# Four edits to a chain of four gated attentions and feed-forwards: a position read, a table's fill, an order of steps, a minimum

## The edit

Four edits stand in it. (a) In l0a `slots` is split: `spots` reads the positions right behind the masked scores, `slots_of` does the rest where `slots` was. (b) `fill_tails` goes; `ternary_ffn` gets the table and fills all of it with empty rows. (c) In l2a TensorE's context projection and positions move behind the projection of x, and VectorE's residual moves in front of the slots. (d) In l3a the minimum leaves VectorE: the centring takes it in as a second operation, and ScalarE makes the null key's exponent as Exp(-Relu(nnk - nmk0)).

```diff
 # attention16, vector
                 masked(i + 2)
                 if routing is not None:
                     router.read(dve, quad(i - 5), ps_l)
+                    router.spots(dve, quad(i - 7), ps_l)
                 summed(i - 1)
                 maximum(i + 2)
                 residual(i)
                 if routing is not None:
-                    router.slots(dve, quad(i - 7), ps_l)
+                    router.slots_of(dve, quad(i - 7), ps_l)
...
 # Router
     def slots(self, dve, q, ps):
+        self.spots(dve, q, ps)
+        self.slots_of(dve, q, ps)
+
+    def spots(self, dve, q, ps):
+        if not self.is_quad(q) or self.cap is None:
+            return
+        V, E, Q, s = self.nc.vector, self.r.experts, self.QUAD, self.s
+        dve.wait_ge(s["pos_ps"], q + 1)
+        pos = ps[:, 0:Q * E].rearrange("p (t e) -> p t e", e=E)
+        self._step(dve, V.tensor_tensor(self.over[:, :, :], pos, self.over_tokens(self.full[:, :]), ALU.is_ge))
+        V.scalar_tensor_tensor(out=self.spot[:, :, :], in0=self.over[:, :, :], scalar=NOWHERE, in1=pos, op0=ALU.mult, op1=ALU.add
+                               ).then_inc(s["pos_read"], 1)
...
 # Router.allot
         dve.wait_ge(s["total_ps"], 1)
-        dve.wait_ge(s["filled"], 4)
-        V.tensor_copy(r.tail[:, :], ps[0:1, 0:E]).then_inc(s["tail_ready"], 1)
+        dve.wait_ge(s["filled"], 2)
...
-    def fill_tails(self, sp):
-        r, s, E = self.r, self.s, self.r.experts
-        sp.wait_ge(s["filled"], 4)
-        sp.dma_start(r.rows_in[E * self.stride:E * self.stride + CHUNK, :].rearrange("(p a) d -> p a d", p=P), self.fill[:, :, :]
-                     ).then_inc(s["tails_filled"], 16)
-        sp.wait_ge(s["tail_ready"], 1)
-        for e in range(E):
-            at = sp.value_load(r.tail[0:1, e:e + 1], min_val=e * self.stride, max_val=e * self.stride + T)
-            sp.dma_start(r.rows_in[bass.ds(at, CHUNK), :].rearrange("(p a) d -> p a d", p=P), self.fill[:, :, :]).then_inc(s["tails_filled"], 16)
...
 # ternary_ffn, sync and gpsimd (FILL = 8)
             sp.dma_start(lnb[:, :], ln_b).then_inc(s["w_in"], 16)
+            sp.wait_ge(s["empty_ready"], 2)
+            count, step = 0, P * FILL
+            for first in range(0, table.shape[0], step):
+                n = min(step, table.shape[0] - first)
+                sp.dma_start(table[first:first + n, :].rearrange("(p a) d -> p a d", p=P), empty[:, 0:n // P, :]).then_inc(s["table_filled"], 16)
+                count += 1
+            sp.wait_ge(s["table_filled"], 16 * count)
...
+            pool.memset(empty[:, :, 0:D], 0.0).then_inc(s["empty_ready"], 1)
+            pool.memset(empty[:, :, D:ROW], NOWHERE).then_inc(s["empty_ready"], 1)
...
 # pair_programs, tensor and vector
             scores(i + 1)
-            project_context(i + 3)
-            router.positions(pe, i - 3, ps_l[:, 256:512])
             turn_p(i)
             turn_x(i + 2)
             values(i)
             project(i + 2)
+            project_context(i + 3)
+            router.positions(pe, i - 3, ps_l[:, 256:512])
...
+            residual(i)
             router.slots(dve, i - 3, ps_l[:, 256:512])
-            residual(i)
...
-        router.tails_filled(sp)
...
 # linear_programs, scalar and vector
+            act.wait_ge(s["above_ready"], t + 1)
             reused(act, s["nvt_ready"], t)
-            nc.scalar.activation(ek[:, I:I + H], nmk[:, :], ACT.Exp, bias=nk[:, :]).then_inc(s["ek_ready"], 1)
+            nc.scalar.activation(ek[:, I:I + H], above[:, :], ACT.Exp, scale=-1.0).then_inc(s["ek_ready"], 1)
+
+        def null_exponents(t):
+            if not is_tile(t):
+                return
+            act.wait_ge(s["mk_ready"], t + 1)
+            reused(act, s["ek_ready"], 2 * t)
+            nc.scalar.activation(above[:, :], nmk0[:, t % 2, :], ACT.Relu, bias=nnk[:, :], scale=-1.0).then_inc(s["above_ready"], 1)
...
             turned_outputs(i - 1)
+            null_exponents(k)
             key_exponents(k)
...
-            V.tensor_scalar(nmk[:, :], nmk0[:, :], nnk[:, :], None, ALU.min).then_inc(s["mk_steps"], 1)
...
-            V.tensor_tensor(kc[:, :].rearrange("p (c k) -> p c k", k=S), ps_kv[:, :].rearrange("p (c k) -> p c k", k=S),
-                            nmk[:, :].unsqueeze(2).broadcast_to([P, H, S]), ALU.add).then_inc(s["kc_ready"], 1)
+            V.scalar_tensor_tensor(out=kc[:, :].rearrange("p (c k) -> p c k", k=S), in0=nmk0[:, t % 2, :].unsqueeze(2).broadcast_to([P, H, S]),
+                                   scalar=nnk[:, :], in1=ps_kv[:, :].rearrange("p (c k) -> p c k", k=S), op0=ALU.min, op1=ALU.add
+                                   ).then_inc(s["kc_ready"], 1)
```

More of the change, by code:

```diff
@@ L22 @@
 UNROLL = 8
+FILL = 8
 CHUNK = 256
@@ L728, in __init__ @@
         self.chunk_base = ph.sb("chunk_base", [1, MAX_SLOTS // CHUNK], I32)
-        self.tail = ph.sb("tail", [1, experts], I32)
 class Router:
@@ L767, in __init__ @@
             self.more, self.line = sb("more", [P, E, NC]), sb("line", [P, NC])
-            self.fill = sb("fill", [P, CHUNK // P, ROW])
         names = ("wg_in consts step rows_ready turned_ps turned_ready lg_ps lg_read member_ready running_ready pos_ps pos_read "
                  "slots_ready scattered stats_ready gap_ready exp_ready weighed").split()
-        names += "total_ps tail_ready filled tails_filled allotted".split() if cap is None else []
+        names += "total_ps filled allotted".split() if cap is None else []
         names += "aggregated root_ready pool_step".split() if cap is not None or top == 1 else []
@@ L813, in prepare @@
         if self.cap is None:
-            pool.memset(self.fill[:, :, 0:D], 0.0).then_inc(s["filled"], 1)
-            pool.memset(self.fill[:, :, D:ROW], NOWHERE).then_inc(s["filled"], 1)
-            pool.wait_ge(s["filled"], 3)
+            pool.wait_ge(s["filled"], 1)
             pool.tensor_copy(self.starts[:, :], self.starts_i[:, :]).then_inc(s["filled"], 1)
@@ L1035, in slots, with slots_of @@
     def slots(self, dve, q, ps):
+        self.spots(dve, q, ps)
[9 more added lines that the diff above has]
+                               ).then_inc(s["pos_read"], 1)
+    def slots_of(self, dve, q, ps):
         if not self.is_quad(q):
@@ L1038, in slots @@
         V, E, Q, at, s, top = self.nc.vector, self.r.experts, self.QUAD, self.tiles(q), self.s, self.r.top
-        dve.wait_ge(s["pos_ps"], q + 1)
-        pos = ps[:, 0:Q * E].rearrange("p (t e) -> p t e", e=E)
         if self.cap is not None:
-            self._step(dve, V.tensor_tensor(self.over[:, :, :], pos, self.over_tokens(self.full[:, :]), ALU.is_ge))
-            V.scalar_tensor_tensor(out=self.spot[:, :, :], in0=self.over[:, :, :], scalar=NOWHERE, in1=pos, op0=ALU.mult, op1=ALU.add
-                                   ).then_inc(s["pos_read"], 1)
             dve.wait_ge(s["pos_read"], q + 1)
@@ L1047, in slots @@
         else:
-            spot = pos
+            dve.wait_ge(s["pos_ps"], q + 1)
+            spot = ps[:, 0:Q * E].rearrange("p (t e) -> p t e", e=E)
         chosen = V.tensor_tensor(self.chosen[:, :, :, :], self.picks[:, q % 2, :, :, :], spot.unsqueeze(1).broadcast_to([P, top, Q, E]), ALU.mult)
@@ L1586, in x_eps_of, with ternary_ffn @@
                                   ).then_inc(self.s["eps_ready"], 1)
-def ternary_ffn(nc, core, name, gate, wfcT_dram, wprojT_dram, ln_w, ln_b):
+def ternary_ffn(nc, core, name, gate, wfcT_dram, wprojT_dram, ln_w, ln_b, table):
     F = wfcT_dram.shape[1]
@@ L1611, in ternary_ffn @@
         half = ph.sb("half", [P, 1])
+        empty = ph.sb("empty", [P, FILL, ROW])
         xn = ph.sb("xn", [P, 2, D])
@@ L1855, in sync @@
         router.load(sp)
-        router.fill_tails(sp)
     def gpsimd(pool):
@@ L2073, in done @@
         router.scattered(eng)
-        router.tails_filled(eng)
     return Programs(sync, tensor, scalar, vector, gpsimd), rows_sent, psum_free, done, router.s["allotted"]
@@ L2117, in linear_programs @@
     pq = ph.sb("pq", [P, I])
-    nmk0 = ph.sb("nmk0", [P, H])
-    nmk = ph.sb("nmk", [P, H])
+    nmk0 = ph.sb("nmk0", [P, 2, H])
+    above = ph.sb("above", [P, H])
     kc = ph.sb("kc", [P, I])
@@ L2143, in linear_programs @@
         "x_shifted xnT_ps xnT_ready q_ps m_ps qsq_ready ve_ready roots_ready qb_ready mq_ready qc_ready pq_ready qT_ps qT_ready "
-        "k_ps mk_steps kc_ready ek_ready kS_ps kS_ready v_ps v_ready nvt_ready cm_ps cmb_ready rk_ready cms_ready "
+        "k_ps mk_ready above_ready kc_ready ek_ready kS_ps kS_ready v_ps v_ready nvt_ready cm_ps cmb_ready rk_ready cms_ready "
         "o_ps rq_ready o1_ready mo_steps vo_ready oT_ps oT_ready y_ps x_ready summed").split()}
@@ L2548, in key_maximum @@
             dve.wait_ge(s["k_ps"], t + 1)
-            V.tensor_reduce(nmk0[:, :], ps_kv[:, :].rearrange("p (c k) -> p c k", k=S), AX.X, ALU.max, negate=True).then_inc(s["mk_steps"], 1)
+            reused(dve, s["above_ready"], t - 1)
```

(3 more changed lines are left out.)

8 lines of the change are left out of this document (2 added, 6 removed).

## The computation

```
for l in range(4):
    x = x + tanh(g_xattn[l]) * attention_l(layernorm(x), context)
    x = x + tanh(g_ffn[l])   * feed_forward_l(layernorm(x))
```

```
k = concatenate([nk, k], axis=2)      # the null key in front
q = softmax(q, axis=-1) * SCALE
k = softmax(k, axis=2)
ctx = einsum('bhnd,bhne->bhde', k, v)
out = layer_norm(einsum('bhnd,bhde->bhne', q, ctx)) @ Wout
```

## The kernel as it stood

| | us |
|---|---|
| median of 3 runs | 1633.01 |
| lowest and highest run | 1629.68, 1636.93 |
| profiled execution | 1631.4 |
| its span, first to last instruction | 1629.3 |
| l0a, l1f, l2a with the allotment | 27 to 271, 561 to 663, 664 to 831 |
| l2e, l3a, l3e | 831 to 1005, 1005 to 1345, 1345 to 1600 |

### Profiler output for the unedited kernel

The page is one execution under the profiler, slowest core; times in us unless marked ns, Lnnn a source line. Parts: engine busy times, 40 slices in busy tenths (PEclk is TensorE's granted clock), DMA queues, the critical chain, the costliest instruction groups (busy, mean ns, idle before and its releaser), DMA issues.

```text
span 1629.3 us, 36139 instructions
## 1 busy us (share of the span) xinstructions
PE 1236.2 (76%) x11766; PEld 990.4 (61%) x11766; DVE 954.7 (59%) x2776; ACT 728.4 (45%) x1775; POOL 849.9 (52%) x1119
## 2 busy tenths in 40 slices
PE   3887872954888689765349998598888846999991
PEld 2666762853666467444338887366666645888881
DVE  3878682227999767476432223598889842444444
ACT  2766550322888545354114434566555521222222
POOL 1356565334777323635624444677888763333334
PEclk9999795985999889786569999799999967999996
DMA  5322201743333100201167775200001001222215
GB/s 137 107 91 94 77 10 37 206 138 95 107 108 113 29 1 1 73 14 39 54 184 208 205 199 146 51 2 5 17 17 57 17 27 52 75 65 63 78 36 159
DMA packets 153116, 130.04 MB, mean 80 GB/s; under 512 B 21482, under 2 KB 129788, under 8 KB 152960
## 3 DMA queue, kind: packets, MB, share of 16 engines
q1 hardware_dynamic: 130816, 101.57, 22.0%
q0 software_dynamic: 11264, 21.07, 3.8%
q10 hardware_dynamic: 10880, 5.41, 1.3%
HBM read 89.77 MB, written 40.57 MB: 80 GB/s over the span
## 4 chain that ended last, share of the span: by engine, by line
PE 30%; DVE 7%; issue 6%; POOL 6%; ACT 4%; DMA 2%; another core or an unknown queue 2%; SPq 1%; POOLq 0%; ACTq 0%; DVEq 0%
PE l3e_ps_y L1301 4%; PE l3e_ps_h L1291 4%; PE l2e_ps_y L1301 4%; PE l2e_ps_h L1287 3%; PE l3e_ps_h L1292 3%; PE l3a_ps_ym L2391 1%; POOL l_rows_in L1066 1%; PE l3a_ps_q L2304 1%; PE l3a_ps_kv L2320 1%; DVE l3e_hT L1345 1%; ACT l3e_sT L1321 1%; POOL l3a_cms L2213 1%; POOL l3a_nvt L2230 1%; DVE x L682 1%
## 5 line engine op out<-in xcount | busy, mean ns | idle before, releaser
L1371 POOL DMA_INDIRECT l_rows_out<-l3e_y,l3e_target x80 | 77.7, 971 | 166.5 <-DVE l3e_y L1359 149.4
L1321 ACT ACTIVATE l3e_sT<-l3e_ps_h 128x256 f32<-128x256 f32 x160 | 61.3, 383 | 187.6 <-PE l3e_ps_h L1292 151.3
L1371 POOL DMA_INDIRECT l_rows_out<-l2e_y,l2e_target x80 | 77.8, 972 | 97.9 <-DVE l2e_y L1357 75.2
L1318 ACT ACTIVATE l2e_hT<-l2e_ps_h,l2e_b 128x256 f32<-128x256 f32 x160 | 67.8, 474 | 132.3 <-PE l2e_ps_h L1287 123.4
L1345 DVE TENSOR_TENSOR l3e_hT<-l3e_sT,l3e_ps_h 128x256 f32<-128x256 f32 x160 | 67.3, 421 | 99.1 <-ACT l3e_sT L1321 94.9
L1291 PE MATMUL l3e_ps_h<-l3e_xT,l3e_w 128*128 128x256 f32 x320 | 100.5, 396 | 5.2 <-DVE l3e_hT L1345 0.9
L1292 PE MATMUL l3e_ps_h<-l3e_xT,l3e_w 128*128 128x256 f32 x320 | 96.0, 382 | 0.0
L1066 POOL DMA_INDIRECT l_rows_in<-l2a_rt_rows,l2f_slot x64 | 62.3, 974 | 60.3 <-DVE l2f_slot L1056 40.6
L1301 PE MATMUL l2e_ps_y<-l2e_w,l2e_hT 128*128 128x128 f32 x640 | 85.0, 281 | 4.7 <-issue 3.1
L1301 PEld LDWEIGHTS l2e_ps_y<-l2e_w,l2e_hT 128*128 128x128 f32 x640 | 76.3, 191 | 11.6 <-issue 8.8
L1287 PE MATMUL l2e_ps_h<-l2e_xT,l2e_w 128*128 128x256 f32 x320 | 78.0, 388 | 1.0 <-DVE l2e_xT L1336 0.6
(11 more groups left out here) (526 smaller groups left out, 3744.8 us busy)
## 6 DMA issues: line engine op xcount, KB each, us to landing
l2e_w<-in_L_ffn_w SPq DMA_DIRECT2D x80, 256.0 KB
l1a_side<-in_fside_Bx16xSxS SPq DMA_DIRECT2D x32, 512.0 KB, 3.6
l0e_w<-in_L_ffn_w SPq DMA_DIRECT2D x32, 256.0 KB
l_rows_in<-l0a_fill_rows SPq DMA_DIRECT2D x14, 528.0 KB, 2.7
l_rows_out<-l0a_fill_rows SPq DMA_DIRECT2D x12, 512.0 KB
l3e_w<-in_L_ffn_W SPq DMA_DIRECT2D x24, 256.0 KB
l2e_rows<-l_rows_in ACTq DMA_DIRECT2D x40, 132.0 KB
l3e_rows<-l_rows_in SPq DMA_DIRECT2D x40, 132.0 KB
```

The source lines that it names most:

```text
L1318: nc.scalar.activation(hT[:, b, f, :], ps_h[f][:, 0:CHUNK], act_func, **bias).then_inc(sems["h_ready"], 1)
L1321: nc.scalar.activation(sT[:, f % 2, :], ps_h[f % 2][:, 0:CHUNK], act_func).then_inc(sems["s_ready"], 1)
L1371: pool.indirect_dma_start(out=r.rows_out, out_offset=bass.IndirectOffsetOnAxis(ap=target[:, c % 2, a:a + 1], axis=0), in_=y[:, c % 2, a, : ...
```

## Expected

No engine was taken to bound the whole (TensorE busy 76%), so each edit was priced in its own stage: -21 - 4 - 9 = -34 from 1631.4 gives 1597.4, with 1.6 to the median 1599 us, range 1585 to 1613.

## Timing with the edit

The kernel now needs 2.1% less time.

The changed kernel takes 1599.6 us (median of 9 runs, 1593.6 to 1605.0) against 1632.8 before (10 runs): a ratio of 0.9793, 95% interval 0.9764 to 0.9821, or 34 us less, 29 to 39. The forecast was 1599.

A forecast was written before the change was run, and what follows sets the result against it.

The forecast's parts named there:

- the sign at 0.91: Whole kernel: a chance of 0.91 that it gets faster by over 0.5% (under 1624.8 us).
- The tail fills: Seam from third attention to experts: without other edits, gather 5.9 us earlier, or 9 if scatters decide; feed-forward hides the fill.
- The first attention: TensorE's six waits for the router's spots, 11.9 us: moving the spots ahead gives -4, bounds 0 and -9.6.
- The third attention: New order makes VectorE's steps and scatters 14 us earlier; with the fills, gather at 810 instead of 831.04, -21.
- the new wait at the slots: Third attention: VectorE's wait for TensorE's read positions, put at nothing; uncovered, at most 5 us.
- the 6.4: Third attention: VectorE's single wait of 6.4 us for something the trace does not name; a third counted as gain.
- The linear attention: Minimum leaves VectorE, ScalarE gets 32 activations: -9 us, half of 17.5, bounds -2 and -17.5.
- the third: Rival: only the tail wait goes, new waits at the slots, allotment is the end; -6, 1627 us; chance 0.08.
- the first rival: GpSimd bounds the linear attention and the first attention's steps; only the seam's -21 stays, 1612 us; chance 0.15.
- a wait of VectorE at the slots: Sign of being wrong: a new wait of VectorE for the positions of over 1 us a step.
- an allotment that ends the chain: Sign of being wrong, third attention: an allotment that still takes 22 us and ends the chain later than 812.
- that longer busy time of GpSimd: Sign of being wrong: GpSimd busy longer in the linear attention, where it was 195.79 of the middle 240 us.

The follow-up runs named there:

- the second scatters late: The changed kernel with the scatters of each token's second expert put behind VectorE's allotment: 1600.3 us in a single run.

## Review

### Why the prediction was right in the sum and not in its terms

The time came out as forecast, 1599.6 for 1599, inside the range and with the sign at 0.91. That is luck: the sum held because two misses cancel.

- **The tail fills: right.** -9 for 6 to 9 alone, and the fill hidden: 18.52 MB in 49.9 us are 371 GB/s, between the 287 and the 410 worked out from one fill. The estimate from the Trainium skill's HBM Reference (Specifications), 52 us at the core's share, is near those 49.9.
- **The first attention: the step that failed first.** "GpSimd is still in a scatter ... So I count half of it, -4", with -9.6 as the bound. It gave 17 to 25 alone. The keys that the next scores need were widened before the scatter (134.31, scatter at 135.94), so GpSimd hid nothing there; and the bound left out TensorE's clock, which fell behind the idle. The trace of before had it: the same turned probabilities took 0.99 behind the wait and 0.66 without one.

```profile
131.20 0.66 PE L428 MATMUL l0a_ps_t<-ident,l0a_p 128*128 128x128 f32 x4
...
134.43 0.99 PE L428 MATMUL l0a_ps_t<-ident,l0a_p 128*128 128x128 f32 x4 [2.23 <-DVE l0a_rt_spot L1043]
```

- **The third attention: the step that failed the other way.** "I put it at nothing, since the residual and its statistics cover it", of the new wait at the slots, and "the scatters move with VectorE's steps, 14 earlier". VectorE's last residual came 11 to 14 earlier, the last slots 2 at most, and the gather 149.5 us behind the stage's first matmul, where the forecast's 810 would be 141. The long new wait isn't one for positions: TensorE's were there at 761.8 in the changed kernel, and VectorE went on at 769.61, 0.5 behind the end of a run of sixteen scatters.

```profile
761.13 0.64 PE L1031 MATMUL l2a_ps_l<-l2a_rt_running,l2a_rt_ones 128*128 128x32 f32 x2
...
769.61 0.22 DVE L1060 TENSOR_TENSOR l2a_rt_chosen<-l2a_rt_picks,l2a_ps_l 128x64 f32<-128x64 f32 x1 [8.33 <-remote]
```

The slow allotment was of this kind, and it, with the 6.4 in the earlier trace rows, was read as a single oddity. What the 6.4 was stays open: TensorE's values were done at 735.2 and VectorE went on at 739.33, so 4.1 of it was no wait for values, but it ended in the middle of a run of eight (733.5 to 743.4) and not behind one.

```profile
734.05 1.13 PE L1929 MATMUL l2a_ps_o<-l2a_cx,l2a_pT 128*128 128x128 f32 x8 [2.67 <-issue]
...
739.33 1.12 DVE L2033 SCALAR_TENSOR_TENSOR x<-l2a_ps_o,l2a_rgate,x 128x128 f32<-128x128 f32 x4 [6.41 <-remote]
```

- **The linear attention: right, 7 for 9.** The rule from the Trainium skill's ScalarE: Activation LUTs (Rules for kernel authors) does not hold against it here: the activation costs 304 ns in ScalarE's idle time, and the stage got shorter.
- **The rivals.** None came as written, but the third had the right place: the order's gain was taken back at the slots, and the allotment is the end. Against the first rival, the minimum gave its 7 although GpSimd is busier after the change, 200.55 us of 240 (1020 to 1260), before 195.79.
- **The signs.** Three that the prediction named as signs of being wrong came although the time was right: a wait of VectorE at the slots (9.1, though not for positions), an allotment that ends the chain (148.5 us behind the stage's first matmul, where the sign's 812 would be 143), and that longer busy time of GpSimd.

### What to carry to other kernels

Price a wait of TensorE twice: what it idles, and what the matmuls behind it lose to the lower clock; compare the duration of the same group with and without the wait ahead. Before moving work so that one engine gets ahead, look what the engine behind it does to the others while it catches up: here a long run of scatters cost VectorE about as much as the waits that were removed. A step's gain counts only at the event that releases the next stage, so follow that event, not the nearest wait.

### What the runs showed of the hardware

- A run of GpSimd's scatters, 1.28 us apart, mostly leaves VectorE alone for its first 5 to 15 us. Beyond, in the runs of 16 and more, VectorE's small dependent operations come 0.7 or 1.4 us apart in place of 0.2, or it stands still for up to 8.3 us, until up to 4 us behind the run. Runs of eight show it less: single waits of up to 4.3 that begin 7 to 10 us into the run, most of them over within 1.7 behind it. At runs of six at most 1.4 is left, and at runs of four nothing. An allotment that began 5.7 us into a run of 28 took 7.4 us, about as with runs of four (7.3); one that began 12.2 us into a run of 27 took 22.3. What in the chip does this stays open: the packets of the last scatter had ended 0.9 us behind it, so it is no backlog of data, and no run tried another kind of transfer in its place.
- The other way round, GpSimd's and VectorE's timelines with the second scatters late:

```profile
757.65 0.97 POOL L1077 DMA_INDIRECT l_rows_in<-l2a_rt_rows,l2f_slot  x1 [1.72 <-DVE l2f_slot L1067]
...
761.76 0.97 POOL L1077 DMA_INDIRECT l_rows_in<-l2a_rt_rows,l2f_slot  x1 [0.30 <-issue]
764.83 0.97 POOL L1077 DMA_INDIRECT l_rows_in<-l2a_rt_rows,l2f_slot  x1 [2.10 <-DVE l2f_chunk_base L1122]
766.11 4.49 POOL L1077 DMA_INDIRECT l_rows_in<-l2a_rt_rows,l2f_slot  x1 [0.30 <-issue]
```

```profile
765.32 4.43 DVE L1501 TENSOR_TENSOR x<-x,l2c_lnp 128x4096 f32<-128x4096 f32 x1
```

A scatter that takes 0.97 else took 4.49 beside VectorE's addition of 4.43 on two operands in SBUF. The Trainium skill (SBUF — State Buffer, Who interferes with whom) says that a VectorE instruction with two inputs in SBUF contends with a GpSimd instruction that reads SBUF; a scatter takes its row numbers from SBUF, and the trace agrees. The same section of the Trainium skill reports a probe in which a tensor_tensor, as this addition is, did not stall DMA; beside this scatter, a DMA that GpSimd issues, the trace shows otherwise.
- In the kernel before, TensorE's clock fell in or right behind each of the five idles of 2.0 to 2.2 us in the first attention's loop, and with the spots alone not behind one of 0.66; kept busy there it stayed at the upper level. Behind an idle of 1.3 us one step earlier it fell in some steps (granted 0.74 from 125.0 to 131.5 in the change) and not in others (1.00 from 125.8 to 131.1 before).
